# Norm spreads in pairs, projection chunks in pairs, two value products held to the next round, two chunks ahead of the FFN output

## What was changed

The 16 spreads go out as eight pairs. Each pair waits until both scales of the pair before are done, and all of them use the banks ps_o and ps_n (before, the last four used ps_b and the last two came in the next slot). The chunks are issued two by two. Chunks 0 and 1 of the round after next are projected and kept at the end of the slot, ahead of the FFN's output matmuls; these now wait for all 16 scales. Windows 14 and 15 are made at the start of the next slot, and the first turn waits for them. ScalarE's and VectorE's lists follow, with the second exponentials and copies at other places between the chunks.

```diff
@@ -45,10 +45,9 @@
 ORDER = [c for g in range(NG) for c in (2 * g, 2 * g + 1, NC // 2 + 2 * g, NC // 2 + 2 * g + 1)]
 PER_GROUP = NC // NG
 NQ = NC // 2
-EARLY = 12
-LATE = 14
 
 ROUNDS = DEPTH * NB
+HELD = 2
 
 QUAD = 4
 NQUAD = NC // QUAD
@@ -762,7 +761,7 @@
 
         def norm_bank(i):
 
-            return (ps_o, ps_n)[i % 2][:] if i < EARLY else ps_b[:, i % 2, :]
+            return (ps_o, ps_n)[i % 2][:]
 
         with nc.Block() as block:
             @block.sync
@@ -986,22 +985,16 @@
                                               wvo[:, j, :, :].rearrange("p g n -> p (g n)"), start=True, stop=True)
                     mm.then_inc(pe_vw.handle, 1)
 
-                def norms(r, i):
-
-                    if i == 0:
+                def norms(r, pair):
+
+                    if pair == 0:
                         pe.wait_ge(dve_parts.handle, dve_parts.at(r, 2))
                         pe.wait_ge(act_att.handle, act_att.at(r, 0))
-                    elif i < 2:
-                        pe.wait_ge(dve_n2.handle, dve_n2.at(r, 1))
-                    elif i < EARLY:
-                        pe.wait_ge(dve_qk.handle, dve_qk.at(r, i - 1))
-                    elif i < EARLY + 2:
-                        pe.wait_ge(act_vw.handle, act_vw.at(r, NW - 1 + i - EARLY))
-                    else:
-                        pe.wait_ge(dve_qk.handle, dve_qk.at(r, i - 1))
-                    rows = slice(32 * (i % QUAD), 32 * (i % QUAD) + 32)
-                    nc.tensor.matmul(norm_bank(i), spread[rows, i // QUAD, :], parts[rows, :], start=True, stop=True)\
-                        .then_inc(pe_spread.handle, 1)
+                    pe.wait_ge(dve_qk.handle, dve_qk.at(r, 2 * pair))
+                    for i in (2 * pair, 2 * pair + 1):
+                        rows = slice(32 * (i % QUAD), 32 * (i % QUAD) + 32)
+                        nc.tensor.matmul(norm_bank(i), spread[rows, i // QUAD, :], parts[rows, :], start=True, stop=True)\
+                            .then_inc(pe_spread.handle, 1)
 
                 def scores(r, g, a):
 
@@ -1031,7 +1024,7 @@
 
                     pe.wait_ge(pool_prob.handle, pool_prob.at(r, g + 1))
                     if g == 0:
-                        pe.wait_ge(dve_qk.handle, dve_qk.at(r, NC))
+                        pe.wait_ge(act_vw.handle, act_vw.at(r, NW))
                     else:
                         pe.wait_ge(act_t.handle, act_t.at(r, g))
                     for t in range(NT):
@@ -1092,6 +1085,8 @@
                     pe.wait_ge(dve_h.handle, dve_h.at(r, m + 1))
                     if m == 0:
                         pe.wait_ge(w_in["w2"], r // NB * 16 + 16)
+                        if r + 1 < ROUNDS:
+                            pe.wait_ge(dve_qk.handle, dve_qk.at(r + 1, NC))
                     mm = nc.tensor.matmul(ps_n[:], w2[:, m, :], hid[:, m, :], start=m == 0, stop=m == FM - 1)
                     if m == FM - 1:
                         mm.then_inc(pe_ff.handle, 1)
@@ -1104,10 +1099,10 @@
                     head_sums(0, NQUAD - 1)
                     for j in range(4):
                         value_weights(0, j)
-                    for w in range(NW):
+                    for w in range(NW - HELD):
                         weighted_values(0, w)
-                    for i in range(NC - 2):
-                        norms(0, i)
+                    for pair in range(NQ):
+                        norms(0, pair)
 
                 def slot(r):
                     rn = r + 1
@@ -1120,40 +1115,32 @@
                         for w in range(*span):
                             weighted_values(rn, w)
 
-                    def spreads(*span):
-                        for i in range(*span):
-                            norms(rn, i)
-
-                    norms(r, NC - 2)
+                    if r == 0:
+                        chunks(0, 2)
                     scores(r, 0, 0)
-                    norms(r, NC - 1)
-                    chunks(0, 1)
                     scores(r, 0, 1)
-                    chunks(1, 4)
+                    for w in range(NW - HELD, NW):
+                        weighted_values(r, w)
+                    chunks(2, 4)
                     scores(r, 1, 0)
-                    chunks(4, 5)
                     scores(r, 1, 1)
                     pe.wait_ge(dve_ff.handle, dve_ff.at(r, 0))
                     head_sums(rn, 0)
-                    chunks(5, 6)
+                    chunks(4, 6)
                     turn(r, 0)
-                    chunks(6, 7)
                     scores(r, 2, 0)
-                    chunks(7, 8)
                     scores(r, 2, 1)
+                    chunks(6, 8)
                     values(r, 0)
-                    chunks(8, 9)
                     head_sums(rn, 1)
-                    chunks(9, 10)
+                    chunks(8, 10)
                     turn(r, 1)
-                    chunks(10, 11)
                     scores(r, 3, 0)
-                    chunks(11, 12)
                     scores(r, 3, 1)
+                    chunks(10, 12)
                     values(r, 1)
-                    chunks(12, 13)
                     head_sums(rn, 2)
-                    chunks(13, 14)
+                    chunks(12, 14)
                     turn(r, 2)
                     chunks(14, NC)
                     values(r, 2)
@@ -1172,36 +1159,35 @@
                         windows(0, 2)
                     windows(2, 5)
                     ln_mean(r)
-                    for i in range(3):
-                        spreads(i, i + 1)
-                        windows(5 + i, 6 + i)
+                    norms(rn, 0)
+                    windows(5, 7)
+                    norms(rn, 1)
                     ln_variance(r)
-                    for i in range(3, 6):
-                        spreads(i, i + 1)
-                        windows(5 + i, 6 + i)
+                    windows(7, 9)
+                    norms(rn, 2)
+                    windows(9, 11)
+                    norms(rn, 3)
                     ffn_in(r, 0)
-                    for i in range(6, 8):
-                        spreads(i, i + 1)
-                        windows(5 + i, 6 + i)
                     ffn_in(r, 1)
-                    for i in range(8, 10):
-                        spreads(i, i + 1)
-                        windows(5 + i, 6 + i)
-                    spreads(10, EARLY)
+                    norms(rn, 4)
+                    windows(11, 12)
                     ffn_in(r, 2)
-                    windows(15, NW)
-                    pe.wait_ge(dve_qk.handle, dve_qk.at(rn, EARLY))
-                    ffn_out(r, 0)
-                    spreads(12, 13)
-                    ffn_out(r, 1)
-                    spreads(13, 14)
-                    ffn_out(r, 2)
+                    norms(rn, 5)
+                    windows(12, 13)
+                    norms(rn, 6)
+                    windows(13, NW - HELD)
+                    norms(rn, 7)
+                    if rn + 1 < ROUNDS:
+                        project(rn + 1, 0)
+                        project(rn + 1, 1)
+                    for m in range(FM):
+                        ffn_out(r, m)
 
                 def last(r):
                     scores(r, 0, 0)
-                    norms(r, NC - 2)
                     scores(r, 0, 1)
-                    norms(r, NC - 1)
+                    for w in range(NW - HELD, NW):
+                        weighted_values(r, w)
                     for g in range(NG):
                         if g + 1 < NG:
                             scores(r, g + 1, 0)
@@ -1337,53 +1323,54 @@
                             keep_values(rn, w)
 
                     table()
-                    chunks(0, 3)
+                    if r == 0:
+                        chunks(0, 2)
+                    for w in range(NW - HELD, NW):
+                        keep_values(r, w)
+                    chunks(2, 3)
                     exps(r, 0)
                     chunks(3, 6)
                     exps(r, 1)
                     keep_T(r, 0)
-                    chunks(6, 8)
+                    chunks(6, 10)
                     exps(r, 2)
-                    chunks(8, 10)
                     keep_T(r, 1)
-                    chunks(10, 12)
+                    chunks(10, 14)
                     exps(r, 3)
-                    chunks(12, 14)
                     keep_T(r, 2)
                     chunks(14, NC)
                     keep_T(r, 3)
+                    inverse(rn)
+                    keep_sum(r)
                     if rn % NB == 0:
-                        inverse(rn)
-                        keep_sum(r)
                         for j in range(4):
                             keep_weights(rn // NB, j)
-                        windows(0, 2)
-                    else:
-                        inverse(rn)
-                        keep_sum(r)
-                        windows(0, 2)
-                    windows(2, 3)
+                    windows(0, 3)
```

(38 more changed lines are left out.)

## The computation

```python
def attn_layer(x, Wqkv, qs, ksc, Wo):
    qkv = x @ Wqkv
    q, k, v = jnp.split(qkv, 3, -1)
    ...
    q = l2norm(q) * qs
    k = l2norm(k) * ksc
    ...
    q = q * cos * scale + rotate_half(q) * sin * scale
    k = k * cos * inv + rotate_half(k) * sin * inv
    out = local_attention(q, k, v)        # windows of 32, each sees itself and the one before
    out = out.transpose(0, 2, 1, 3).reshape(b, n, INNER)
    return out @ Wo

def ffn_layer(x, g, bln, W1, b1, W2, b2):
    mu = x.mean(-1, keepdims=True)
    var = ((x - mu) ** 2).mean(-1, keepdims=True)
    xn = (x - mu) / jnp.sqrt(var + 1e-05) * g + bln
    hg = xn @ W1 + b1
    a, gate = jnp.split(hg, 2, -1)
    return a * jax.nn.gelu(gate, approximate=False) @ W2 + b2

for i in range(DEPTH):
    x = attn_layer(shift_tokens(x), ...) + x
    x = ffn_layer(shift_tokens(x), ...) + x
```

## Where the time went without the edit

| | |
|---|---|
| time, median of 3 | 2466.94 us (2457.47 to 2467.57) |
| profiled execution, its own time | 2467.69 us |
| its span | 2465.9 us |
| TensorE matmul busy | 2206.1 us (89%), 28656 instructions |
| TensorE weight load busy | 1129.7 us (46%) |
| VectorE busy | 1363.6 us (55%) |
| ScalarE busy | 1381.3 us (56%) |
| GpSimd busy | 1277.9 us (52%) |
| granted TensorE clock, mean | 0.966 of full speed |

### Profiler output for the unedited kernel

The page is one execution under the profiler, slowest core; times in us unless marked ns, Lnnn a source line. Parts: engine busy times, 40 slices in busy tenths (PEclk is TensorE's granted clock), DMA queues, the critical chain, the costliest instruction groups (busy, mean ns, idle before and its releaser), DMA issues. The chain is left out here.

```text
span 2465.9 us, 67624 instructions
## 1 busy us (share of the span) xinstructions
PE 2206.1 (89%) x28656; PEld 1129.7 (46%) x28656; DVE 1363.6 (55%) x1922; ACT 1381.3 (56%) x2392; POOL 1277.9 (52%) x628
## 2 busy tenths in 40 slices
PE   7888888558999999999999999999999999999985
PEld 5555555223454444444444444444444444444433
DVE  2377777524556545665456654566545665456643
ACT  3344444335656666665666656666666665666643
POOL 0122222216765757656576475765757656576530
PEclk9899999778999999999999999999999999999998
DMA  1000000023232213322233231332213322233201
GB/s 43 0 1 1 1 1 1 0 90 73 63 88 61 79 44 71 87 62 73 50 70 88 55 84 44 70 87 62 78 44 70 87 62 72 50 71 70 57 15 35
DMA packets 48632, 133.41 MB, mean 54 GB/s; under 512 B 15268, under 2 KB 18640, under 8 KB 46416
## 3 DMA queue, kind: packets, MB, share of 16 engines
q1 hardware_dynamic: 48336, 129.15, 21.2%
HBM read 26.34 MB, written 2.10 MB: 12 GB/s over the span
## 5 line engine op out<-in xcount | busy, mean ns | idle before, releaser
L886 POOL TENSOR_TENSOR part<-part,rot 128x1024 f32<-128x1024 f32 x192 | 457.0, 2380 | 601.7 <-DMA part<-raw 601.7
L893 POOL TENSOR_TENSOR qk<-part,qk 128x1024 f32<-128x1024 f32 x192 | 457.2, 2381 | 9.6
L1411 DVE TENSOR_TENSOR qk<-ps_a,rot 128x512 f32<-128x512 f32 x384 | 260.5, 679 | 258.8 <-issue 137.7
L985 PE MATMUL ps_b<-wvo,xs 128*32 128x512 f32 x3072 | 398.2, 605 | 4.1 <-ACT wvo L1259 4.1
L1251 ACT ACTIVATE raw<-ps_a 128x512 f32<-128x512 f32 x384 | 226.3, 589 | 203.4 <-PE ps_a L951 201.4
L1273 ACT ACTIVATE vw<-ps_b 128x512 f32<-128x512 f32 x384 | 220.2, 591 | 119.0 <-PE ps_b L985 118.4
L1254 ACT ACTIVATE sqr<-raw 128x512 f32<-128x512 f32 x384 | 242.6, 632 | 36.9 <-ACT raw L1251 2.2
L951 PE MATMUL ps_a<-xs_hi,wqk_hi 128*128 128x512 f32 x384 | 192.2, 500 | 61.9 <-DVE qk L1411 39.7
L1432 DVE TENSOR_TENSOR qk<-qk,ps_o 128x512 f32<-128x512 f32 x144 | 99.1, 688 | 263.5 <-PE ps_o L1003 247.8
L456 ACT ACTIVATE a_probs<-a_bank,a_nmax 128x128 f32<-128x128 f32 (+3 forms) x256 | 132.2, 525 | 178.3 <-DVE a_nmax L480 178.2
L899 POOL TENSOR_TENSOR prob<-prob,sinv 128x1024 f32<-128x1024 f32 x96 | 184.2, 1918 | 79.1 <-DVE sinv L1459 79.1
(11 more groups left out here) (179 smaller groups left out, 3532.2 us busy)
## 6 DMA issues: line engine op xcount, KB each, us to landing
part<-raw SPq DMA_DIRECT2D x768, 128.0 KB, 2.3
w_load<-in_b_wqk SPq DMA_DIRECT2D x6, 1024.0 KB, 5.1
rot<-in_b_rot SPq DMA_DIRECT2D x6, 1024.0 KB, 4.8
w_load<-in_b_wvT SPq DMA_DIRECT2D x6, 512.0 KB, 3.8
w_load<-in_b_wo SPq DMA_DIRECT2D x6, 512.0 KB, 4.6
w<-in_b_w SPq DMA_DIRECT2D x6, 342.0 KB, 2.9
w<-in_b_w SPq DMA_DIRECT2D x6, 171.0 KB
a_up<-in_x SPq DMA_DIRECT2D x1, 1024.0 KB, 4.9
```

What stands on the lines that cost most here:

```text
L886: nc.gpsimd.tensor_tensor(part[:, s, :, :], part[:, s, :, :], rot[:, side, 1:2, :].broadcast_to([P, 2, T]), ALU.mult).then_inc(pool_sin.ha ...
L893: nc.gpsimd.tensor_tensor(qk[:, c:c + 2, WIN:], part[:, s, :, :], qk[:, c:c + 2, WIN:], ALU.add)\
L985: mm = nc.tensor.matmul(ps_b[32 * j:32 * j + 32, w % 2, :], xs[:, r % 2, w * WIN:(w + 1) * WIN], wvo[:, j, :, :].rearrange("p g n -> p (g ...
L1411: nc.vector.tensor_tensor(qk[:, ORDER[i], WIN:], ps_a[:, 1, i % 2, :], rot[:, side, 0, :], ALU.mult)\
```

## Forecast, written ahead of the run

TensorE, busy for 89% of the span, was taken to set the pace. Savings less new waits left 1.1 us a round in the second half and 1.0 us in the first: 2.1 us x 23 = 48 us, so 2420 us, range 2385 to 2455 us.

## Measured

New time over old: 0.9657, so faster.

The changed kernel takes 2381.45 us (median of four runs, 2376.81 to 2388.95) against 2467.26 us. The ratio is 0.9657, with a 95% interval of 0.9636 to 0.9678: 86 us less. The profiled execution has a span of 2375.0 us.

The account below looks back on a forecast made before the run.

Parts of the forecast that it names:

- Moving work over the slot boundary mostly fills or opens the wait ahead of the first turn: First half: the first turn already waits 1.52 us for GpSimd's division, so work moved there mostly fills or opens that wait.
- The chain from the end of the first scores to the first turn: First half, ahead of the first turn: the chain through GpSimd's division stays about 10 us long.
- Pairing the spreads saves 2.9 us a slot: Second half, TensorE: fourteen lone spreads and one pair become eight pairs, 15 x 0.42 us become 8 x 0.42 us.
- Fewer changes of form give 1 us: TensorE: chunks and windows issued in pairs change form less often, an estimated 1 us more a round.
- 2.3 us of new waits behind the scales: Second half: pairs wait for both scales, about 2.3 us, at the pairs behind normalise and behind the gated products.
- 1.4 us before the last turns: The last exponential stands behind two chunks more, which can cost about 1.4 us before the last turns.
- The sum: Per round: about 1.1 us left in the second half and 1.0 us in the first, 2.1 us x 23 rounds = 48 us.

## Review

### Why the prediction was wrong

The direction was right; the size was not. I forecast 47 us less (2420 us, at the lowest 2385 us), and the kernel lost 86 us. A slot, one of the 23 rounds of about 75 us that repeat, lost 3.4 us where 2.1 us were forecast (78 of the 86 us); the rest came from slots that had been longer than the others.

**The main cause is the two chunks projected ahead of the FFN output.** With the chunks put back behind the boundary and all else kept, the changed kernel took 2494.21 us, 113 us more; with chunks and held windows both put back it took 2465.38 us, which is the time before (ratio 1.0004). With the chunks ahead kept and only the windows put back it took 2392.12 us. The chunks do three things. They fill 1.5 us in which TensorE would stand for the last two scales. They leave the stretch from the FFN output to the first turn: with the chunks ahead and only the windows put back it is 2.1 us shorter than with both put back. And the waits behind which the granted clock fell to half are gone: that ahead of the FFN output, which the rest of the change creates, and the long one ahead of the first turn. The kernel before waited there for 2.2 to 2.7 us instead of 1.5 us in seven of 22 slots, when GpSimd's sine product stood 1.1 to 1.9 us longer for the DMA copy of chunks 0 and 1; in six of the seven the clock fell.

Step by step:

- *Moving work over the slot boundary mostly fills or opens the wait ahead of the first turn*, so the shift had no term. This is the step that failed. The chain from the end of the first scores to the first turn did stay near 10 us as forecast (10.14 us before, 9.85 us after), but it starts only where the first scores end. They end 4.70 us behind the start of the FFN output now, against 7.88 us before: the four spreads and the chunk that left this stretch come off the slot in full. And I never asked what stands between the last scales and the FFN output. There was no wait there before; requiring all sixteen scales made one of 1.5 us, and the two chunks (1.6 us) fill it, so that they cost nothing where they now stand.
- *TensorE's clock* was in no term. Half clock and late copies in the kernel before account for what the ordinary slot does not: 8 us by the medians, 16 us between the two profiled executions. The trace of the kernel before showed it, in a slot with a wait of 2.24 us and projection matmuls of 0.63 us instead of 0.40 us behind it.
- *Pairing the spreads saves 2.9 us a slot.* Running at once is worth a quarter of that. With both spreads of a pair made to read the same rows, which keeps the number and the places of the matmuls, the changed kernel took 2397.12 us: 16 us more, 0.7 us a slot. A lone spread costs 0.42 us mainly because it stands alone: two in the same rows cost 0.66 us, not 0.84 us. With ten spreads of the kernel before paired and nothing else changed, 11 us came off where 2.1 us a slot had been worked out. The Trainium skill, TensorEngine Tiling (Array Packing), section Key Properties, says that tiles of the array run independently and that changing the tiling mode drains TensorE; the trace agrees with the first by starts 0.00 us apart in different rows against 0.34 us in the same, and with the second by the FFN output products, 0.88 us each in a row and 1.06 us each with a spread between.
- *Fewer changes of form give 1 us.* With twelve of the chunks issued singly again the ordinary slot grew by 0.53 us, for the chunks alone; the time, 2395.5 us, is 14 us longer by the medians and 8 us by the ratios, with intervals that overlap.
- *2.3 us of new waits behind the scales.* Too large by 1.1 us: they measure 0.34 + 0.45 + 0.44 = 1.23 us, and another 0.16 us is for ScalarE. *1.4 us before the last turns*: waits of 0.84 and 0.67 us are there, but the stretch from the first turn to the mean grew by 0.32 us only. It did not move either when its chunks were issued singly (33.96 us against 34.00 us), so TensorE's load does not set it.
- *The sum.* 2.9 + 1.0 - 2.3 - 1.4 is 0.2 us, and I wrote 2.1 us: 1.1 us in the second half, where the terms give 1.6 us, and 1.0 us in the first, where they give a loss. Measured were 2.04 us from the mean to the next scores and 1.36 us from the scores to the mean. The terms as written did not carry the number, so that it came within a factor of two is luck.

The parts do not add. Pairing the spreads in the kernel before gave 11 us; paired spreads and paired chunks without the shift gave nothing; the held windows are worth about 10 us with the chunks ahead (0.39 us in the ordinary slot; the intervals of the two times overlap) and cost 29 us without them. What the chunks ahead would give in the kernel before, by themselves, was not tried.

### What to carry to other kernels

A saving on the busiest engine ends at the next wait, and the wait it makes may cost more than its length, as the waits of 1.5 us here behind which the clock fell: so look for independent work of the next round that just fills it, here two projections of 1.6 us in a wait of 1.5 us. Where a short chain shares an in-order engine with a product that waits for a DMA, start that DMA before the chain starts, and read the slots that are longer than the others, not only the typical one. Matmuls of 32 rows are worth pairing in different rows, but first ask how much of the price of a lone one is the change of form around it.

### What the runs showed of the hardware

- Waits of only 1.5 us were enough in many slots: behind the wait of 1.53 us ahead of the FFN output the granted clock fell in ten of 22 slots of the changed kernel with chunks and windows both put back, and in sixteen of 22 with the chunks alone put back, and then six matmuls took 4.2 to 5.5 us instead of 2.8 us. The length of the wait does not decide it alone. In the kernel before, fourteen waits of 1.5 us ahead of the first turn did not show it, one of 1.73 us did, and so did six of 2.2 to 2.7 us, but not one of 2.41 us (first the turn behind 1.73 us, slow, then that behind 2.41 us, which took the usual 1.09 us):

```profile
1550.63 1.39 PE L1040 MATMUL ps_b<-ident,prob 128*128 128x128 f32 x8 [1.73 <-POOL prob L899]
...
2320.40 1.09 PE L1040 MATMUL ps_b<-ident,prob 128*128 128x128 f32 x8 [2.41 <-POOL prob L899]
```

What decides stays open.
- Two matmuls of 32 rows start 0.00 us apart in different rows and 0.34 us apart in the same rows.
- A DMA copy issued 5.06 us into the slot every time was ready 1.1 to 1.9 us later in seven of 22 slots. The trace of the changed kernel with chunks and windows both put back shows what stood beside it. There the copies of chunks 0 and 1 go out from 4.4 us into the slot on and land by 8.5 to 8.7 us in sixteen slots and by 9.5 to 10.2 us in six. In exactly these six a packet of 16 KB of the instruction queue starts 6.3 to 7.5 us into the slot, among the copies; in the sixteen none of that size starts between 4.5 and 8.1 us. In the kernel before this holds for six of the seven late slots. That the packet delays the copy was not tested.
